# Twelve expert tiles inside the attention loop, values kept in SBUF, closing loads issued together

## The edit

- The table is made in two parts: a first one, in iteration 30, names the first 12 tiles from the counts after group 4; a second one, in iteration 37, names the other 27. The tiles' code of each engine is called from the attention loop from iteration 33 on, one tile per iteration, after the loop's own work. The first 12 tiles share one PSUM bank for their results. The pads at the experts' ends are all issued by SyncE, ahead of tile 12.
- The values stay in SBUF (`v_ones`) for the whole kernel.
- The parts have three buffers. The stacks are loaded one step earlier in the projection; of four stacks three are cleared by VectorE at the start and loaded in the projection, the fourth is cleared by GpSimd in iteration -1 and loaded by SyncE in iteration 0.
- The norm's shift and what follows it lie one iteration later.
- The closing loads go to eight buffers instead of two, so they don't wait for the sums.

```diff
-    XB, CB, TB, WB = 2, 3, 8, 4
+    XB, CB, KB, TB, WB, YB = 2, 3, 3, 8, 4, 4
-        parts = [[sb(f"parts{a}{i}", [P, NP3, GT], BF16) for a in range(2)] for i in range(XB)]
-        vp = [sb(f"vp{i}", [P, GB, H, VW]) for i in range(XB)]
+        parts = [[sb(f"parts{a}{i}", [P, NP3, GT], BF16) for a in range(2)] for i in range(KB)]
+        v_ones = sb("v_ones", [P, B, H, VW])
         def clear_queries(e, i):
-            e.memset(qst[i][:, :, :].bitcast(F32), 0.0).then_inc(filled[i], 1)
+            e.tensor_copy(qst[i][:, :, :].rearrange("p h n -> p (h n)").bitcast(F32),
+                          zero_col[:, 0:1].to_broadcast([P, H * S])).then_inc(filled[i], 1)
...
-                if b % 2 == 0 and b // 2 < 2:
+                if b % 2 == 0 and b // 2 < QKB - 1:
                     load_key_stack(sp, b // 2)
-                elif b in (4, 5):
-                    load_key_stack(sp, b - 2)
...
-            pipeline(sp, [(-2, load), (2, store_key), (1, store_value), (3, store_query),
-                          (6, store_bias), (5, first_keys), (5, first_queries)], NG, XB)
+            pipeline(sp, [(-2, load), (2, store_key), (3, store_query),
+                          (6, store_bias), (4, first_keys), (4, first_queries)], NG, XB)
...
-            pipeline(gp, [(0, rstd), (3, query_third), (2, key_third), (0, fill), (1, pad_rows)], NG, XB)
+            pipeline(gp, [(0, rstd), (3, query_third), (2, key_third)], NG, XB)
...
-            clear_queries(v, 0)
-            v.wait_ge(s_vconst, 2)
-            clear_keys(v, 0)
+            for i in range(QKB - 1):
+                clear_queries(v, i)
+                clear_keys(v, i)
...
-        U_RSTD, U_X2, U_X2T, U_LG, U_POS, U_SCAT = 2, 2, 3, 4, 5, 6
-        LAST = B - 1 + U_SCAT + GB
+        U_RSTD, U_X2, U_X2T, U_LG, U_POS, U_SCAT = 2, 3, 4, 5, 6, 7
+        LAST = B - 1 + U_SCAT
+        EARLY_G, EARLY, EARLY_AT, FIRST_TILE = 4, 12, 30, B + 2
...
+                if t == 0:
+                    load_query_stack(sp, QKB - 1)
+                    load_key_stack(sp, QKB - 1)
...
                 if 0 <= t - 1 < B:
                     values_t(t - 1, t)
+                experts_tensor(pe, t - FIRST_TILE)
...
+                if t >= FIRST_TILE and t - FIRST_TILE < NT:
+                    experts_scalar(act, t - FIRST_TILE)
...
+                g = group_at(t, U_RSTD + 1)
+                if g is not None:
+                    shift(g)
                 g = group_at(t, U_LG)
                 if g is not None:
                     rank(g)
...
-                g = group_at(t, U_RSTD)
-                if g is not None:
-                    shift(g)
+                if t == EARLY_AT:
+                    early_table(v)
+                if t == LAST - 1:
+                    final_table(v)
+                experts_vector(v, t - FIRST_TILE)
...
+        def y_ps(t):
+            return banks[7] if t < EARLY else banks[5 + t % 2]
...
-            sp.wait_ge(s_table, 2)
             for t in range(NT):
+                if t == 0:
+                    sp.wait_ge(s_table, 2)
+                    sp.wait_ge(s_z, halves(B - 5, 1))
+                    for i in range(SG):
+                        sp.wait_ge(s_scat[i], scattered(EARLY_G - (EARLY_G - i) % SG))
+                if t == EARLY:
+                    pad_ends(sp, range(E))
+                    sp.wait_ge(s_pad, 16 * E)
+                    sp.wait_ge(s_idle, 16)
+                    for i in range(SG):
+                        sp.wait_ge(s_scat[i], scattered(NR - 1 - (NR - 1 - i) % SG))
+                    sp.wait_ge(s_table, 4)
                 rows(t)
-                if t >= 2:
-                    weights(t)
+                weights(t)
...
-            def load(b, k, g):
-                if begun(b - 1):
-                    sp.wait_ge(s_final, b - 1)
+            def load(b):
+                if b >= YB:
+                    sp.wait_ge(s_y12[b % YB], 32)
                 for n in range(2):
-                    sp.dma_start(y12[k][:, n, :, :], answer[bass.ds(n * T, T), :].rearrange("(s b) d -> s b d", b=B)[:, bass.ds(b * GB, GB), :]).then_inc(s_y12[k], 16)
+                    sp.dma_start(y12[b][:, n, :, :], answer[bass.ds(n * T, T), :].rearrange("(s b) d -> s b d", b=B)[:, bass.ds(b * GB, GB), :]).then_inc(s_y12[b % YB], 16)
```

More of the change, by code:

```diff
@@ L239, in build @@
         s_nan = sem("s_nan")
-        q_out = [sem(f"q_out{i}") for i in range(XB)]
-        k_out = [sem(f"k_out{i}") for i in range(XB)]
-        v_out = [sem(f"v_out{i}") for i in range(XB)]
+        q_out = [sem(f"q_out{i}") for i in range(KB)]
+        k_out = [sem(f"k_out{i}") for i in range(KB)]
         s_alive = sem("s_alive")
@@ L359, in query_parts @@
                 v.wait_ge(s_qfull, b + 1)
-                v.tensor_tensor(rest[k][0][:, :], qfull[k][:, :], parts[k][0][:, 0, :], ALU.subtract).then_inc(s_rest[0], 1)
+                v.tensor_tensor(rest[k][0][:, :], qfull[k][:, :], parts[b % KB][0][:, 0, :], ALU.subtract).then_inc(s_rest[0], 1)
                 v.wait_ge(s_rest[0], b + 1)
-                v.tensor_copy(parts[k][0][:, 1, :], rest[k][0][:, :]).then_inc(s_part2[0], 1)
+                v.tensor_copy(parts[b % KB][0][:, 1, :], rest[k][0][:, :]).then_inc(s_part2[0], 1)
             def bias_parts(b, k, g):
@@ L630, in build @@
         t_end = sb("t_end", [1, E])
+        early_count = sb("early_count", [1, E])
+        taken_end = sb("taken_end", [1, E + 1])
+        taken = sb("taken", [1, E + 1])
+        step = sb("step", [1, E])
+        left = sb("left", [1, E])
+        first_row = sb("first_row", [1, 1])
         ones_e = sb("ones_e", [1, E])
@@ L970, in attend_scalar @@
                     normalised_copy(t - 2)
-                g = group_at(t, U_X2 + 1)
+                g = group_at(t, U_X2)
                 if g is not None:
-                    for j in range(GB // 2, SIZE[g]):
+                    for j in range(min(GB // 2, SIZE[g])):
                         x2_norm(g, j)
@@ L984, in attend_scalar @@
                 if g is not None:
-                    for j in range(min(GB // 2, SIZE[g])):
+                    for j in range(GB // 2, SIZE[g]):
                         x2_norm(g, j)
-            act.wait_ge(s_pex, NR)
-            act.activation(gelu_ready[:, :], eps[:, 0:1], ACT.Gelu)
+                if t >= FIRST_TILE and t - FIRST_TILE < NT:
+                    experts_scalar(act, t - FIRST_TILE)
         def attend_vector(v):
@@ L1081, in place @@
                 v.wait_ge(s_pos, g + 1)
+                if g == EARLY_G + 1:
+                    v.tensor_copy(early_count[:, :], count[0:1, :])
                 v.tensor_tensor(slot[:, 0:n, :], pvT_ps[:, POS0:POS0 + n * E].rearrange("p (b e) -> p b e", e=E),
@@ L1214, in clamp_low @@
                 gp.tensor_scalar(z, z, E_TOP, E_LOW, ALU.min, ALU.max).then_inc(s_clampA, 1)
-            for t in range(-AHEAD, LAST + 1):
+            for t in range(-AHEAD, LAST + GB):
                 g = group_at(t, U_RSTD + 1)
@@ L1225, in attend_pool @@
                     split_maxima(t + AHEAD)
+                if t == -1:
+                    late_fills_pool(gp)
                 if 0 <= t < B:
@@ new lines, in early_table @@
+            v.wait_ge(s_t, 12)
+            v.tensor_scalar(table[:, 0, 0:n], exp_f[:, 0:n], E - 1.0, None, ALU.min).then_inc(s_table, 1)
+            v.wait_ge(s_t, 14)
+            v.scalar_tensor_tensor(rows_f[:, 0:n], iota_t[:, 0:n], float(TP), moved_by[:, 0:n], ALU.mult, ALU.add).then_inc(s_t, 1)
+            v.tensor_tensor(step[:, :], taken[:, 1:E + 1], taken[:, 0:E], ALU.subtract).then_inc(s_t, 1)
+            v.wait_ge(s_t, 15)
+            v.tensor_scalar(table[:, 1, 0:n], rows_f[:, 0:n], float(QROWS - TP), None, ALU.min).then_inc(s_table, 1)
@@ new lines, in early_table, with final_table @@
+            v.wait_ge(s_t, 16)
+        def final_table(v):
+            n, z = NT - EARLY, 16
+            passed_by = iota_t[:, 0:n, None].to_broadcast([1, n, E])
+            v.wait_ge(s_posr, NR)
+            v.tensor_scalar(ends[:, :], count[0:1, :], float(DUMMY), None, ALU.add).then_inc(s_ends, 1)
+            v.scalar_tensor_tensor(n_e[:, :], count[0:1, :], float(DUMMY), qbase[0:1, :], ALU.add, ALU.subtract).then_inc(s_t, 1)
+            v.wait_ge(s_t, z + 1)
+            v.tensor_tensor(n_cmp[:, :, :], n_e[:, :, None].to_broadcast([1, E, KT]),
+                            iota_k[:, None, :].to_broadcast([1, E, KT]), ALU.is_gt).then_inc(s_t, 1)
+            v.wait_ge(s_t, z + 2)
+            v.tensor_reduce(tiles[:, :], n_cmp[:, :, :], X, ALU.add).then_inc(s_t, 1)
+            v.wait_ge(s_t, z + 3)
+            v.tensor_tensor(left[:, :], tiles[:, :], taken[:, 0:E], ALU.subtract).then_inc(s_t, 1)
+            v.wait_ge(s_t, z + 4)
+            v.tensor_tensor_scan(t_end[:, :], ones_e[:, :], left[:, :], 0.0, ALU.mult, ALU.add).then_inc(s_t, 1)
+            v.tensor_tensor(gap[:, :], step[:, :], left[:, :], ALU.subtract).then_inc(s_t, 1)
```

(78 more changed lines are left out.)

154 lines of the change are left out of this document (61 added, 93 removed).

## What the kernel has to compute

```python
x = x + tanh(g_xattn) * cross_attention(layernorm(x), ctx_768)    # scores clipped, softmax, 16 heads
def _L0_ffn_ref(x, Wg, W1, b1, W2, b2):                           # E=8, F=512, K=2
    P = softmax(einsum('bsd,de->bse', x, Wg))
    _, topk_idx = top_k(P, K)
    mask = one_hot(topk_idx, E).sum(-2)
    P_topk = P * mask
    P_norm = P_topk / (P_topk.sum(axis=-1, keepdims=True) + EPS)
    h = gelu(einsum('bsd,edf->ebsf', x, W1) + b1[:, None, None, :])
    y_e = einsum('ebsf,efd->ebsd', h, W2) + b2[:, None, None, :]
    return einsum('ebsd,bse->bsd', y_e, P_norm)
x = x + tanh(g_ffn) * _L0_ffn_ref(layernorm(x), Wg, W1, b1, W2, b2)
```

## Where the time went without the edit

| what | value |
|---|---|
| time, median of 3 | 516.05 us |
| profiled execution, its own time | 516.83 us |
| its span | 514.8 us |
| mean granted TensorE clock | 0.863 of full speed |
| busy: PE, DVE, POOL, ACT | 375.0, 293.1, 269.7, 222.2 us |
| DMA moved | 79.48 MB |

### One profiled run, no edit

The page is one execution under the profiler, slowest core; times in us unless marked ns, Lnnn a source line. Parts: engine busy times, 40 slices in busy tenths (PEclk is TensorE's granted clock), DMA queues, the critical chain, the costliest instruction groups (busy, mean ns, idle before and its releaser), DMA issues.

```text
span 514.8 us, 11390 instructions
## 1 busy us (share of the span) xinstructions
PE 375.0 (73%) x3729; PEld 311.3 (60%) x3731; DVE 293.1 (57%) x860; ACT 222.2 (43%) x421; POOL 269.7 (52%) x363
## 2 busy tenths in 40 slices
PE   1778645488878787879786750299999999999200
PEld 0545413376657676758674630199999999999200
DVE  6899746266877787877783455124344343434144
ACT  2453420265757575665665521054434343444000
POOL 9585531135356777775767557125454545455400
PEclk9987875599998999997998755599999999999755
DMA  5557887134444456635311004667777777774276
GB/s 150 163 158 215 256 252 200 26 98 110 130 108 127 133 156 177 185 107 152 94 44 33 17 26 138 162 179 202 215 213 224 208 212 217 207 225 132 88 226 208
DMA packets 84735, 79.48 MB, mean 154 GB/s; under 512 B 14850, under 2 KB 71910, under 8 KB 82374
## 3 DMA queue, kind: packets, MB, share of 16 engines
q1 hardware_dynamic: 71384, 51.74, 36.3%
q10 hardware_dynamic: 8750, 17.57, 11.9%
q0 software_dynamic: 4544, 9.45, 5.5%
HBM read 55.99 MB, written 22.74 MB: 153 GB/s over the span
## 4 chain that ended last, share of the span: by engine, by line
PE 46%; DVE 13%; POOL 13%; DMA 9%; issue 8%; ACT 6%; SPq 2%; ACTq 1%; POOLq 0%; DVEq 0%
PE bank L1380 14%; PE sc L1364 13%; PE bank L821 4%; POOL queue_rows L1186 4%; ACT zE L953 4%; DMA zE<-answer_rows 3%; PE sc L788 3%; DVE mx L993 3%; DVE xn L343 3%; PE sc L775 2%; DMA row_maxima<-mrow 2%; POOL zE L1214 2%; PE bank L1352 2%; POOL rs L1209 2%; POOL rs L390 1%
## 5 line engine op out<-in xcount | busy, mean ns | idle before, releaser
L1456 POOL DMA_INDIRECT answer_rows<-kst,dest x78 | 74.7, 957 | 85.5 <-issue 65.8
L1401 ACT ACTIVATE kst<-sc,bias 128x256 f32<-128x256 f32 x156 | 63.2, 470 | 100.9 <-PE sc L1364 100.5
L1186 POOL DMA_INDIRECT queue_rows<-stage,idx x64 | 64.4, 1006 | 26.0 <-issue 26.0
L1380 PEld LDWEIGHTS bank<-kst 128*128 128x128 f32 x624 | 75.7, 192 | 1.9
L1380 PE MATMUL bank<-kst 128*128 128x128 f32 x624 | 75.8, 275 | 0.0
L953 ACT ACTIVATE zE<-sc,lift,alive 128x1024 f32<-128x1024 f32 x64 | 73.5, 1199 | 4.9 <-PE sc L788 4.9
L1364 PE MATMUL sc<-qst,kst 128*128 128x256 f32 x312 | 75.6, 386 | 0.0
L993 DVE TENSOR_REDUCE mx<-sc 128x8 f32<-128x1024 f32 x64 | 75.1, 1215 | 0.0
L1214 POOL TENSOR_SCALAR zE<-zE 128x1024 f32<-128x1024 f32 x64 | 55.0, 863 | 31.9 <-ACT zE L953 30.5
L1364 PEld LDWEIGHTS sc<-qst,kst 128*128 128x128 f32 x312 | 57.5, 195 | 6.3
L788 PE MATMUL sc<-qst,kst 128*128 128x128 bf16 x512 | 42.2, 239 | 17.0 <-DMA qst<-row_maxima 11.7
(11 more groups left out here) (160 smaller groups left out, 583.3 us busy)
## 6 DMA issues: line engine op xcount, KB each, us to landing
kst<-in_L_ffn_W SPq DMA_DIRECT2D x78, 256.0 KB, 3.1
qst<-q_parts ACTq DMA_DIRECT2D x12, 576.0 KB
kst<-k_parts ACTq DMA_DIRECT2D x36, 192.0 KB
qst<-queue_rows SPq DMA_DIRECT2D x39, 132.0 KB, 2.7
zE<-answer_rows SPq DMA_DIRECT2D x16, 256.0 KB, 3.8
k_parts<-parts SPq DMA_DIRECT2D x16, 192.0 KB, 2.6
q_parts<-parts SPq DMA_DIRECT2D x16, 192.0 KB, 3.5
v_ones<-vp SPq DMA_DIRECT2D x8, 288.0 KB, 2.9
```

Source lines behind the costliest of these rows:

```text
L1186: gp.indirect_dma_start(out=queue, out_offset=bass.IndirectOffsetOnAxis(ap=idx[g % SG][:, j, n:n + 1], axis=0), in_=stage[g % SG][:, j, n, ...
L1380: i = pe.matmul(y_ps[p][:, j * D:(j + 1) * D], hidT[p][:, f, j * P:(j + 1) * P], w2t[t % WB][:, f, :], start=(f == 0), stop=(f == FT - 1))
L1401: i = act.activation(hidT[p][:, f, :], h_ps[p][f // 2][:, (f % 2) * TP:(f % 2 + 1) * TP], ACT.Gelu, bias=bias[t % TB][:, f:f + 1])
L1456: gp.indirect_dma_start(out=answer, out_offset=bass.IndirectOffsetOnAxis(ap=dest[k][:, j:j + 1], axis=0), in_=y[k][:, j, :], in_offset=Non ...
```

## On the chip

Faster: a run takes 5.6% less time than it did.

The changed kernel took 487.0 us (median of four runs, 483.2 to 491.7) against 515.25 us: ratio 0.944, 95% interval 0.936 to 0.953. It is faster, and the time lies in the range, but 28 us were gained where 42 were forecast. Medians of the kernel before differ by up to 3 us from one set of runs to the next, so runs are compared by their ratio to the kernel before, and the traces by where their stretches end. The ratios leave out slow runs, those over 1.5% above the fastest of their kernel, and the trace of the run with the fills back on GpSimd (497.0 us) is of such a run.

A forecast was written before the change was run, and what follows sets the result against it. Bounds named: a DMA queue before attention, VectorE's wait for GpSimd in it, TensorE's two stages in the tiles, load rounds at the end. Gains 8 + 8 + 18 + 6 = 40 us and a little more gave 473 us, range 457 to 490.

The forecast's parts named there:

- The front: Before the attention loop: half the bytes ahead of the maxima 6 us, projection some 5, less 3 for clears; about 8 us.
- The shift: Attention loop: VectorE's wait for GpSimd's 1.03 us power goes in each of eight groups, about 8 us gained.
- The overlap: From attention's end through the tiles: tiles start 32 us earlier, less 10 for shared steps and 4 for a stall; net 18.
- the slow steps: Early tiles: five steps share the engines with the routing, 2 us each, 10 us lost.
- The start: After attention: tile 0 starts about two short iterations after the scores end, near 299 on the old scale, 32 us earlier.
- The stall: At tile 12: its pads, issued only after tile 7 on one queue, stall it by some 4 us.
- The close: At the end: with all loads in flight only the bytes count, 6 MB in 28 us before; 22 us expected, 6 gained.
- The clock: When the tiles begin: TensorE's clock, 1.2 GHz there before, need not fall; a little more gain, not sized.
- The case that I named for a slower kernel: Tiles: waiting interleaved steps keep TensorE at 1.2 GHz for fifteen tiles, 52 us more, giving 528 us; slower 0.02.

## Review

### Why the prediction was right in direction and 14 us too hopeful

**The main cause.** The kernel became 28.8 us faster in the traced executions (514.8 to 486.0 us) by four gains of 7 to 12 us each, none of which dominates: the attention loop starts earlier (11.7 us by batch 3), the closing read-back goes in two rounds of loads instead of four (7.9 us), the norm's shift lies one iteration later (TensorE is done 7.4 us later with it put back), and twelve tiles overlap the routing. This last part, which gave the change its name, looks like the largest: the first tile starts 26.9 us sooner behind the last attention batch. But 20.0 us of that are given back before the tiles end, and with the overlap alone undone TensorE finished only 7.5 us later and the kernel took 0.947 of the time before instead of 0.944. Added up, the four give 34.5 us, not 28.8: the shift and the overlap, each undone alone, are worth 14.9 us, but between batch 3 and the end of the tiles the whole change gained only 9.2 us. So the parts are not independent; no run undid the two together.

The time lay 3 us below the upper end of the forecast range (457 to 490 us). That was partly luck: the front and the close gave 3.7 and 1.9 us more than forecast and hid part of what the overlap lacked.

**The front.** I forecast 8 us: 6 for loads no longer queued ahead of the first row maxima, 5 for the fills taken off GpSimd and the third buffer, minus 3 for VectorE's clears. Measured 11.7 us by batch 3. The start of the kernel varies by up to 5 us between traces with the same code there, so the parts are rough:

- The fills are a large part. With them back on GpSimd the values of batch 0 came 6.2 us later, net of the clears that VectorE is spared. VectorE's normalising operation takes 581 ns with GpSimd not filling, and 844 ns with the fills back. The Trainium skill, in "SBUF — State Buffer", section "Who interferes with whom", says that GpSimd and a VectorE operation in a two-port mode, which `tensor_scalar` can enter, take a pair of SBUF ports from each other for whole instructions; the trace agrees, 967 ns before and 581 after.
- The first maxima waited 7.1 us less (11.81 to 4.74), close to the 6 forecast. With the fourth stack cleared by VectorE and loaded ahead of them again, batch 0's values came 7.3 us later (2.4 by the clears, 4.8 by the longer wait), but batch 3's only 2.0 us later. The load was moved, not removed, and then stood ahead of batch 3's maxima, whose store took 8.0 us. I had the whole 6 us kept.
- By subtraction 3.3 us of the 16.8 at batch 0 are left for the third buffer and for the values that stay in SBUF. With the fourth stack ahead as before the change, the first maxima still waited 2.2 us less (9.57 against 11.81), which fits the missing bytes of the values. But no run took the third buffer or the values' place away, and 3.3 us are within the scatter.

With the fourth stack loaded from ScalarE's queue, the store of batch 3's maxima took 3.2 us instead of 8.0, that of batch 2's 4.9 instead of 1.8, and batches 0 to 3 took 16.0 us instead of 21.9: the order in one queue made most of the stop, but bytes in another queue still slow a small transfer. The Trainium skill, "DMA: Bandwidth & Descriptors", section "Queues, rings and completion order", states that each DMA engine takes turns between queues packet by packet; the trace agrees, as a small transfer in a queue of its own passed the large one, in 4.9 us where it took 8.0 behind it in the same queue. In that run the kernel took 0.939 of the time before, not clearly less than 0.944.

**The shift.** I forecast that each of eight groups pays 1.03 us for VectorE's wait for GpSimd, 8 us in all. With the shift put back TensorE was done 7.4 us later, and the kernel took 0.964 of the time before. The size was right, but the place only in part: about 3 us lie in the loop, little more than the traces scatter there, and 3 us before the first tile, where the last groups' chains are on the path. So the count of eight groups at 1.03 us each is not what was measured, and that the sum agrees is in part luck. Having seen the trace after, I took this term for lost, as batches 3 to 31 pass only 2.3 us faster than before; the run refuted that. A trace that compares two kernels shows the sum of all parts, and here the table for the first twelve tiles adds its own steps to the same stretch.

**The overlap, the step that failed.** I forecast that tiles would start 32 us earlier, less 10 for steps in which they share the engines with the routing, less 4 for a stall at tile 12, the first tile that needs the late tokens and the pads: 18 us. Measured: 26.9, minus 10.5, minus 9.5, which leaves 6.9. The sum of the slow steps was priced well, but not their spread: five steps of 2 us each were forecast, and 7.0 of the 10.5 us fell on one step, from tile 3 to tile 4. The start was 5 us too hopeful (and the place named for tile 0, 299 us against 332.68, would even have been 33.7 us earlier): 9.6 us lie between the last values and the first tile, where I had put about 3, because two iterations of short dependent steps lie between them. The stall was priced at less than half. SyncE issues all eight pads in 8.57 us, and only behind the weights of tile 11, which wait for the results of tile 7. TensorE stood still for 7.3 us and then ran its next stage at 1.2 GHz (granted clock 0.55 of full from 350 to 355 us; 3.41 us for eight matmuls instead of 1.73). With one pad issued behind each of tiles 4 to 11, the tiles took 6.9 us less and the kernel 0.931 of the time before, the best measured.

The slow steps in the trace of the changed kernel, the waits of TensorE between 276 and 351 us:

```profile
PE bank L1384 <- DMA qst<-queue_rows: 7.3, 1, 7.3
PE bank L1415 <- DVE qst L1464: 6.8, 2, 5.1
```

The second line is the shared result bank: a tile's second stage waits for VectorE to take the tile before, and VectorE first finished a group's placement and the 3 us of the second table. This was read from the trace; no run took it away.

**The close.** I forecast 6 us from all sixteen loads being in flight at once, instead of four rounds of loads and sums; measured 7.9, and with the loads waiting for the sums again the close took 35.6 us instead of 27.3. The main part of the mechanism, that the sums no longer hold up the loads, was right. But only eight loads were in flight: the second eight were issued from 474.3 us on, when the first had landed, so two rounds stayed (6.17 and 6.42 us). No run had all sixteen in flight.

**The clock.** I expected a little more because the clock need not fall. It fell all the same, to 1.2 GHz: the first tile's first stage took 3.41 us instead of 1.73, as in the kernel before, a second stage at 313.3 us took 3.55 us instead of 1.78, and the first stage of tile 11, behind the hole, again 3.41 us. Each fall came behind a stretch in which TensorE worked little (4.2 of the 9.3 us before 313.3, for one). The case that I named for a slower kernel, the lower clock for fifteen tiles, did not come: the level was back within a tile.

### What to carry to other kernels

An overlap is worth the end of the overlapped stretch, not its start: price each wait that the early work will meet further on, above all the point where it has to fall back on the late data. Whatever must be ready at such a point (here eight small pads) should be issued a little at a time ahead of it, and a small transfer on the path is better off in another queue than a large one (here 3.2 us instead of 8.0), though not free of its bytes; moving the large one later only moves the wait. Judge each part of a bundle by undoing it alone, as a part can pay in full while the stretch in which it acts looks unchanged.

### What the runs showed of the hardware

- Fills on GpSimd hold up VectorE. With four fills of 1.8 to 1.9 us each back in the projection, the 32 normalising operations were busy for 21.9 us instead of 16.7; single ones took up to 2.9 us, where most take 0.33. VectorE's own copy into a 128x2048 f32 stack took 2.9 us beside GpSimd's fill, against 1.2 us alone. In the kernel before it was the other way round: VectorE's copy took 1.2 us and GpSimd's fill beside it 4.8 instead of 1.9 us.
- A DMA issue whose address comes from a loaded value cost SyncE 1.07 us each in a row, the value's load included (eight in 8.57 us).
- With eight loads of 256 KB in flight, the closing slice moved 329 GB/s, the most of any slice of the two kernels; in rounds of four no closing slice of the kernel before moved more than 226.
